# Layer 1's front packed into steps 6 to 13 with its chunk's products starting at step 6, and the adjacency's last 16 rows as one f32r product

## The edit

The last 16 rows of the adjacency are loaded three times, to partitions 0, 32 and 64. From the second chunk of each layer on, ScalarE rounds the three copies to f32r and VectorE (layer 0) or GpSimd (layer 1) replaces the third by what the rounding left out; with the weights laid out in the same way, the three terms of the split product stand side by side in one f32r contraction over 96 partitions. In layer 1 a round's products are turned by six steps: steps 0 to 5 finish chunk f (27 tiles), steps 6 to 15 begin chunk f + 1 (51 tiles), with a number of tiles set for each step. The front of chunk f lies in TensorE's steps 6 to 11 and the other engines' steps 7 to 14; z, the gate and the skip term move to the next round's steps 0 to 2. The diff, cut:

```diff
+THIRD = 32
+THIRDS = 3 * THIRD
...
 FRONT_ACT = ["h", "square", "lnvar", "rstd", "norm", "tail_hi", "tail_lo", "norm_hi", "u0", "u1",
-             "skip0", "skip1", "b_rows", "dbc_hi", "raw0", "abs0", "raw1", "abs1", "dexp", "one_e", "dln", "w_less_1",
-             "gate0", "gate1"]
+             "b_rows", "dbc_hi", "raw0", "abs0", "raw1", "abs1", "dexp", "one_e", "dln", "w_less_1",
+             "skip0", "skip1", "gate0", "gate1"]
 FRONT_DVE = ["scaled", "norm_lo", "dbc_lo", "dt_sum", "dt", "dtu"]
-LAST_FRONT = {5: "norm_lo", 13: "dt_sum", 14: "dtu"}
+LAST_FRONT = {13: "dt_sum", 14: "dtu"}
+TURN = 6
+STEP_TILES = [(5, 0, 0), (0, 4, 0), (5, 0, 0), (5, 0, 0), (0, 4, 0), (4, 0, 0),
+              (1, 4, 0), (0, 2, 3), (5, 0, 0), (4, 0, 0), (2, 1, 0), (4, 1, 0), (6, 0, 0), (6, 0, 0), (6, 0, 0), (6, 0, 0)]
+HEAD = sum(sum(k) for k in STEP_TILES[TURN:])
+HEAD_GROUPS = HEAD // GT
...
-        adjr = both("adjr", [REST, 2, CW])
+        adjr = both("adjr", [THIRDS, 2, CW])
+        rest_parts = both("rest_parts", [THIRDS, CW], F32R)
+        rest_raw = both("rest_raw", [THIRDS, D])
+        rest_w = both("rest_w", [THIRDS, D], F32R)
...
-                    sp.dma_start(adjr[:, par, 0:w], adj_rest[:, c * CW:c * CW + w]).then_inc(rest_in, 16)
+                    settled(sp)
+                    for k in range(3):
+                        sp.dma_start(adjr[k * THIRD:k * THIRD + REST, par, 0:w], adj_rest[:, c * CW:c * CW + w]
+                                     ).then_inc(rest_in, 16)
...
             def one_round(a, f, s, t, par):
-                for g in range(NG):
+                if t is not None:
+                    load_x1(t, par)
+                if f is not None:
+                    for g in range(HEAD_GROUPS, NG):
+                        load_adj(1, f, g, par)
+                for g in range(HEAD_GROUPS):
                     if a is not None:
                         load_adj(1, a, g, 1 - par)
-                    if t is not None and g == 2:
-                        load_x1(t, par)
-                    if t is not None and g == 18:
+                    if t is not None and g == 7:
                         store_out(t, par)
-                    if f is None and s is None and t is None and g == 16:
-
-                        store_x1(NC - 1)
-                        sp.wait_ge(x1_stored, (NC + 1) * 16)
+                if f is None and s is None and t is None:
+                    store_x1(NC - 1)
+                    sp.wait_ge(x1_stored, (NC + 1) * 16)
...
+            def rest_low(f, s, n):
+                behind_drive(s, n)
+                if s is not None:
+                    pool.wait_ge(summed, s * NS + n)
+                pool.wait_ge(rest_hi_ready, f + NC - 1)
+                w = width(f)
+                lo = slice(2 * THIRD, 2 * THIRD + REST)
+                nc.gpsimd.tensor_tensor(rest_parts[lo, 0:w], adjr[lo, f % 2, 0:w], rest_parts[lo, 0:w].bitcast(F32),
+                                        ALU.subtract).then_inc(rest_split, 1)
...
+            def rest_high(c, cc):
+                act.wait_ge(rest_in, 48 * (cc + 1))
+                act.wait_ge(acc_full, cc)
+                w = width(c)
+                nc.scalar.activation(rest_parts[:, 0:w], adjr[:, c % 2, 0:w], ACT.Copy).then_inc(rest_hi_ready, 1)
...
+                    if f is not None and f >= 1 and n == 1:
+                        rest_high(f, f + NC)
+                    if s is not None and n == 0:
+                        w = width(s)
+                        for h in range(HALF):
+                            if s >= 2:
+                                act.wait_ge(projected, s - 1)
+                            nc.scalar.activation(ysum[1 - par][:, h, 0:w], u[1 - par][:, h, 0:w], ACT.Identity,
+                                                 scale=skip_c[:, h:h + 1]).then_inc(front_act, 1)
+                    if s is not None and n == 2:
+                        w = width(s)
+                        for h in range(HALF):
+                            act.wait_ge(front_pe, pe_at(s, f"z{h}"))
+                            if s >= 2:
+                                act.wait_ge(gated, 2 * (s - 1))
+                            nc.scalar.activation(gate[1 - par][:, h, 0:w], misc[h][:, 0:w],
+                                                 ACT.Silu).then_inc(front_act, 1)
+                        nc.scalar.preload_act_table_set(EXP_LN)
                     if f is None:
                         continue
                     w = width(f)
-                    if n == 0:
+                    if n == 7:
                         if f >= 1:
                             act.wait_ge(front_dve, dve_at(f - 1, "dt_sum"))
                         keep_acc(f, f + NC, par, g_s).then_inc(acc_read, 1)
-                    if n == 1:
                         act.wait_ge(front_pe, pe_at(f, "gcn"))
                         nc.scalar.activation(h_s[:, 0:w], misc[0][:, 0:w], ACT.Relu,
                                              bias=gcn_b_c[:, :]).then_inc(front_act, 1)
-                    if n == 2:
+                    if n == 8:
                         act.wait_ge(front_pe, pe_at(f, "centre"))
                         nc.scalar.activation(g_s[:, 0:w], misc[1][:, 0:w], ACT.Square).then_inc(front_act, 1)
-                    if n == 3:
                         act.wait_ge(front_pe, pe_at(f, "var"))
                         nc.scalar.activation(g_s[:, 0:w], misc[0][:, 0:w], ACT.Ln,
                                              bias=eps_c[:, :]).then_inc(front_act, 1)
                         act.wait_ge(front_act, act_at(f, "lnvar"))
                         nc.scalar.activation(g_s[:, 0:w], g_s[:, 0:w], ACT.Exp, scale=-0.5).then_inc(front_act, 1)
...
-                    if n == 5:
+                    if n == 9:
                         act.wait_ge(front_dve, dve_at(f, "scaled"))
...
-                    if n == 7:
+                    if n == 10:
...
-                    if n == 9:
+                    if n == 11:
                         act.wait_ge(front_pe, pe_at(f, "dbc"))
...
-                    if n == 11:
+                    if n == 12:
                         for h in range(HALF):
...
+                    if n == 13:
                         act.wait_ge(front_act, act_at(f, "abs1"))
                         nc.scalar.activation(ta[:, :, 0:w], ta[:, :, 0:w], ACT.Exp, scale=-1.0).then_inc(front_act, 1)
...
+                    if f is not None and n == 9:
+                        w = width(f)
+                        dve.wait_ge(front_act, act_at(f, "norm_hi"))
+                        nc.vector.tensor_tensor(norm_lo[:, PAST:PAST + w], h_s[:, 0:w],
+                                                norm_hi[:, PAST:PAST + w].bitcast(F32), ALU.subtract).then_inc(front_dve, 1)
...
-                    if n == 4:
+                    if n == 8:
                         dve.wait_ge(front_act, act_at(f, "rstd"))
                         nc.vector.tensor_tensor(h_s[:, 0:w], misc[1][:, 0:w], g_s[:, 0:w],
                                                 ALU.mult).then_inc(front_dve, 1)
...
-                    if n == 9:
+                    if n == 11:
                         dve.wait_ge(front_act, act_at(f, "dbc_hi"))
...
+                if first < last == FULL:
+                    if c == 0:
+                        pe.wait_ge(rest_in, 48 * (cc + 1))
+                        if layer == 0:
+                            pe.wait_ge(item_rest_ready, 1)
+                            rest = item_rest[:, :]
+                        else:
+                            pe.wait_ge(node_ready, NC)
+                            rest = node_h[0:REST, FULL * D:(FULL + 1) * D]
+                        nc.tensor.matmul(acc[par][:, 0:w], rest, adjr[0:REST, par, 0:w],
+                                         start=False, stop=True).then_inc(acc_full, 1)
+                    else:
+                        pe.wait_ge(rest_w_ready, layer + 1)
+                        if layer == 0:
+                            pe.wait_ge(rest_lo_ready, c)
+                        else:
+                            pe.wait_ge(rest_split, c)
+                        nc.tensor.matmul(acc[par][:, 0:w], rest_w[:, :], rest_parts[:, 0:w],
+                                         start=False, stop=True).then_inc(acc_full, 1)
...
+                def tiles(n, part):
+                    c, at = (f, HEAD) if n < TURN else (a, 0)
+                    if c is None:
+                        return
+                    first = at + sum(sum(k) for k in STEP_TILES[0 if n < TURN else TURN:n]) + sum(STEP_TILES[n][:part])
+                    products(1, c, par if n < TURN else 1 - par, first, first + STEP_TILES[n][part])
                 for n in range(STEPS):
                     if s is not None:
...
                             spread_c(s, 0, 1 - par)
                         if n + 1 < NS:
                             spread_c(s, n + 1, 1 - par)
+                    tiles(n, 0)
```

(109 more changed lines are left out.)

## What the kernel has to compute

```python
h = jnp.maximum(_layernorm(x), 0.0)                      # x: 10000 x 128, adj: 10000 x 10000, float32
x = x + relu(adj @ (item_feat @ W_item.T + b_item) + (h @ W_user.T + b_user))          # layer 0
h = jnp.maximum(_layernorm(x), 0.0)
h = relu(adj @ h @ gcn_w + gcn_b)                                                      # layer 1
h = (h - mu) * rsqrt(var + eps) * ln_g + ln_b
xz = h @ w_in                                            # 128 -> 2 * 256
xc, z = xz[:, :256], xz[:, 256:]
u = silu(sum(pad(xc)[k:k + L] * conv_w[:, k] for k in range(4)) + conv_b)
dbc = u @ w_xp                                           # 256 -> 8 + 16 + 16
dt = softplus(dbc[:, :8] @ w_dt + b_dt)
hst_t = exp(dt_t * A) * hst_(t-1) + dt_t * B_t * u_t     # 16 states, a scan over the 10000 rows
y = (hst @ C + u * D_skip) * silu(z)
x = x + y @ w_out
```

## The kernel as it stood

| what | before |
|---|---|
| median of 3 runs | 2985.31 us (2984.86 to 2985.37) |
| profiled execution: its time / its span | 2984.21 us / 2982.4 us |
| TensorE busy | 2851.6 us (96%) |
| VectorE busy | 2570.8 us (86%) |
| ScalarE busy | 1812.5 us (61%) |
| GpSimd busy | 891.9 us (30%) |
| DMA, mean | 306 GB/s |

### Its profile

The page is one execution under the profiler, slowest core; times in us unless marked ns, Lnnn a source line. Parts: engine busy times, 40 slices in busy tenths (PEclk is TensorE's granted clock), DMA queues, the critical chain, the costliest instruction groups (busy, mean ns, idle before and its releaser), DMA issues. The chain is left out here.

```text
span 2982.4 us, 29454 instructions
## 1 busy us (share of the span) xinstructions
PE 2851.6 (96%) x9913; PEld 1792.5 (60%) x9913; DVE 2570.8 (86%) x2366; ACT 1812.5 (61%) x2449; POOL 891.9 (30%) x453
## 2 busy tenths in 40 slices
PE   8999999999999999999999999999999999999842
PEld 7788878878887887444555455445554554455521
DVE  7888888888888884049999999999999999999998
ACT  6888888878888885145555455555554555455543
POOL 5100000000000001015445454454544555545554
PEclk9999999999999999999999999999999999999955
DMA  9999999999999999788888888888888888888511
GB/s 341 356 360 361 369 364 359 369 372 356 365 369 362 361 367 328 287 292 295 297 294 293 292 295 292 312 297 297 289 295 289 300 293 309 299 296 275 182 57 38
DMA packets 232333, 911.50 MB, mean 306 GB/s; under 512 B 22131, under 2 KB 84533, under 8 KB 231669
## 3 DMA queue, kind: packets, MB, share of 16 engines
q1 hardware_dynamic: 206708, 825.81, 76.4%
q10 hardware_dynamic: 24704, 82.57, 8.1%
q0 software_dynamic: 768, 1.23, 0.1%
HBM read 898.65 MB, written 10.88 MB: 305 GB/s over the span
## 5 line engine op out<-in xcount | busy, mean ns | idle before, releaser
L1084 PE MATMUL acc<-adjb,node_h 128*128 128x512 f32 (+1 forms) x3120 | 1354.3, 582 | 0.0
L867 DVE TENSOR_TENSOR adj_lo<-adjb,adj_hi 128x1536 fp32r<-128x1536 f32 (+1 forms) x520 | 888.6, 1729 | 186.1 <-ACT adj_hi L578 183.9
L1084 PEld LDWEIGHTS acc<-adjb,node_h 128*128 128x128 f32 x3120 | 591.2, 190 | 660.8 <-issue 644.7
L475 POOL TENSOR_TENSOR ysum<-ysum,weighted 128x1024 f32<-128x1024 f32 (+1 forms) x320 | 738.3, 2307 | 745.1 <-DVE weighted L950 591.2
L578 ACT ACTIVATE adj_hi<-adjb 128x1536 fp32r<-128x1536 f32 (+1 forms) x520 | 745.4, 1451 | 188.2 <-PE acc L1077 115.8
L935 DVE TENSOR_TENSOR_SCAN hist<-decay,state,drive 128x512 f32<-128x512 f32 (+1 forms) x640 | 766.9, 1240 | 2.6 <-ACT decay L636 0.2
L1075 PE MATMUL acc<-adj_hi,item_lo 128*128 128x512 f32 (+1 forms) x1560 | 614.0, 394 | 4.9 <-DVE adj_lo L867 4.6
L1076 PE MATMUL acc<-adj_lo,item_hi 128*128 128x512 f32 (+1 forms) x1560 | 611.0, 392 | 0.0
L636 ACT ACTIVATE decay<-dt,Aneg_c 128x512 f32<-128x512 f32 (+1 forms) x640 | 418.6, 702 | 313.4 <-DVE hist L935 241.1
L1077 PE MATMUL acc<-adj_hi,item_hi 128*128 128x512 f32 (+1 forms) x1560 | 601.3, 385 | 0.0
L919 DVE TENSOR_TENSOR drive<-dtu,b_rep 128x1024 f32<-128x1024 f32 (+1 forms) x320 | 388.3, 1214 | 35.0 <-DVE hist L935 1.4
(11 more groups left out here) (135 smaller groups left out, 1811.5 us busy)
## 6 DMA issues: line engine op xcount, KB each, us to landing
adjb<-in_adj_main SPq DMA_DIRECT2D x988, 768.0 KB, 6.1
b_rep<-b_dram ACTq DMA_DIRECT2D x152, 512.0 KB, 5.7
adjb<-in_adj_last SPq DMA_DIRECT2D x52, 408.0 KB, 4.8
x_in<-in_x SPq DMA_DIRECT2D x19, 256.0 KB, 6.6
x_dram<-x_s SPq DMA_DIRECT2D x19, 256.0 KB, 6.7
x_in<-x_dram SPq DMA_DIRECT2D x19, 256.0 KB, 7.2
out_rows<-x_in SPq DMA_DIRECT2D x19, 256.0 KB, 5.7
node_h<-in_featT SPq DMA_DIRECT2D x3, 1280.0 KB, 9.0
```

Of the source, the lines that this page charges most:

```text
L475: nc.gpsimd.tensor_tensor(y, y, weighted[m % 2][:, :, 0:w], ALU.add).then_inc(summed, 1)
L867: nc.vector.tensor_tensor(adj_lo[:, slot, :, 0:w], adjb[:, slot, :, 0:w], adj_hi[:, k % SPLIT, :, 0:w].bitcast(F32), ALU.subtract).then_in ...
L1084: ins = nc.tensor.matmul(acc[par][:, 0:w], node_h[:, cols], adjb[:, slot, j, 0:w], start=(t == 0), stop=False)
```

## Measured

Slower: a run takes 1.6% more time than it did.

The changed kernel took 3033.01 us (median of 4 runs, 3031.13 to 3033.76) beside 2985.09 us for the kernel before: a ratio of 1.016, with a 95% interval of 1.0142 to 1.0177. It is 48 us slower, 1.6%. The profiled execution has a span of 3031.6 us.

A forecast was written before the change was run, and what follows sets the result against it. TensorE set the pace before; in layer 1 the front's chain, making VectorE wait, would set it after. 2985 - 9 (layer 0) - 24 (start) + 59 (17 rounds) = about 3010 us; predicted 3008, range 2960 to 3032.

The forecast's parts named there:

- the front's chain: Layer 1, from scan 6 to dt: ScalarE 2.4 us, TensorE about 33, ScalarE about 8; 43 us in all.
- The sum: Steady layer 1 round: 43 us of chain against VectorE's 38 us, so VectorE waits about 5 us every round.
- its own round, put at 83.8 us: Layer 1: VectorE's own work per round, about 83.8 us, to which the wait of about 5 us was added.
- the round would be 88.8 us, 59 us more in all: Layer 1: a round takes 88.8 us instead of 85.35, in 17 rounds 59 us more.
- the f32r product in layer 0, put at 9 us: Layer 0: f32r replaces the float32 last-rows product, about 19 times 0.5 us, some 9 us saved.
- the 0.65 to 0.8 us: TensorE, per chunk: saving from a float32 last-rows product of about 1.06 us becoming an f32r one of about 0.23.
- the start of layer 1, put at 24 us: Before the first scan: 27 tiles at 0.87 us leave the pipeline's start, so the weighting comes about 24 us sooner.
- The way to the other side: Layer 1: chain shorter than added up, rounds stay at TensorE's 84.7 us, kernel ends at 2940 us; faster given 0.20.

## Review

### Why the prediction was right about the chain and wrong about the size

The forecast was 3008 us, with 2960 to 3032; measured were 3033.01 us.

- **Main cause.** The packed front made a chain that begins with scan 6 on VectorE, goes through ScalarE's decays and copy of acc, TensorE's gcn (the front's first product) and the products behind it, and comes back to VectorE as dbc, where VectorE waited 3.45 us. TensorE stood idle for 3.55 us in front of gcn in nearly every round, and its granted clock fell, so the chain itself became longer. A round took 90.85 us in place of 85.35. Moving ScalarE's copy of acc one step ahead, and nothing else, brought the round to 86.38 us and the kernel from 3033 to 2957.95 us; putting four tiles ahead of gcn gave 86.39 us and 2959.25 us.
- **Right: that the front's chain, not TensorE's work, would set the round.** The sum was 43 us of chain against 38 us of VectorE's own work, and a loss of 3.45 us a round. With the clock held up by fourteen products ahead of gcn that nobody reads, the round was 88.66 us, 3.31 us more than before. That the two sizes agree so well is partly luck. With the clock held up the chain from the end of scan 6 to dt took 41.9 us and not 43, and VectorE waited 4.4 us a round and not 5; its own round, put at 83.8 us, was 84.2 us.
- **Wrong: that the round would be 88.8 us, 59 us more in all.** The sum priced all of TensorE's products as the kernel before showed them, where the clock read 1.00, and had no term for what a gap in TensorE's stream does to the clock. In a steady round (gcn at 2029.33 us) the granted clock was 0.50 for the 1.86 us of gcn and 0.84 for the next 4.31 us, 1.2 GHz and a mixture of 1.2 and 2.4. This term was missing: 2.19 us a round, about 37 us of the kernel, as the run with the fourteen products shows (2996.07 us). The Trainium skill, page "TensorE: Matmul & The Clock Gate", section "HAM oscillation — how this bites in real kernels", tells of a loop in which a wait in each pass makes TensorE start at half rate in each pass, and prices it at the throttled time times the share of the clock that is missing. The trace agrees: 1.86 times 0.50 and 4.31 times 0.16 are 1.62 us in that round, and by the rows of the products it lost 1.0 us in gcn and 0.7 us in the four tiles. With the clock held up the forecast of 3008 us would have been 12 us too high, so its other errors, taken together, worked against the missing term: layer 0 gave 17 us in place of 9, and the seventeen rounds from the first dtu on cost 50 us in place of 59, mainly since the first of them had taken 92.81 us before and not 85.35.
- **Wrong in place: where VectorE would wait.** The chain was followed to dt, with the wait counted there. VectorE waited earlier on the same chain, in the same round 1.15 us for the layer norm's scale, 0.71 us for c_all and 3.45 us for dbc_parts, and by then dt came in time (ScalarE's logarithm ended at 2070.84 us, VectorE began at 2070.87).
- **Too small: the f32r product in layer 0, put at 9 us.** It took 1.0 us off each chunk (57.72 to 56.72 us), and layer 0 ended 16.8 us sooner. The forecast took 0.5 us a chunk in place of the 0.65 to 0.8 us that it had worked out, since the DMA queues stood at 0.97; they went to 0.98 from 200 to 1080 us, and TensorE stayed busy for all of it. The 0.65 to 0.8 us were too little as well, as the float32 product also widened the spacing around it: from the last f32r product ahead of it to the second one behind it took 1.71 us (261.89 to 263.60 us in the kernel before), and 0.69 us with the f32r product (260.73 to 261.42 us in the changed one). With the float32 product put back into the changed kernel, and its f32r operations gone, the time was 3047.6 us, 14.6 us more.
- **Somewhat too large: the start of layer 1, put at 24 us.** Layer 0 and the start together were put at 33 us; the first dtu came 36.3 us sooner, of which 16.8 us are layer 0's and 19.5 us the start's. That the two together come out close is luck, as their errors cancel in part.
- **The way to the other side** was that rounds stay at TensorE's 84.7 us and the kernel ends at 2940 us. It did not come about here, and even with either repair (four tiles ahead of gcn, or the copy of acc a step sooner) a round is 86.4 us, 1.0 us more than before; VectorE still waits 1.7 us for dbc_parts (1.2 us before). The repaired kernels gain some 25 us on the one before: about 41 us in layer 0, the start and the first round, less 16.5 us in the steady rounds.

### What to carry to other kernels

When work is packed closer, follow one datum around all engines and compare that loop with the busiest engine's own time over the same stretch: here 43.5 us passed from the end of scan 6 to dt, and VectorE's own work in that time was 38.2 us, though no engine's own work filled the round. Where two engines pace each other in program order, look at what stands ahead of the operation that hands over; one copy moved by a step was worth 75 us. And when a sum leaves TensorE idle, add what the clock costs behind the gap: here 2.2 us a round with a gap of 3.55 us, on the chain that was already the longest.

### What the runs showed of the hardware

- TensorE's clock fell around gaps of 3.55 us, and with the float32 last-rows product put back around gaps of 2.79 us as well (gcn again 1.87 us to the next start). It stayed at 1.00 behind shorter idle times: 0.3 us with fourteen unread products ahead of gcn, 0.6 us with four tiles moved ahead of gcn, 1.2 us with the copy of acc a step sooner, and one of 1.47 us in the first round with the float32 product put back.
- The reading did not fall at the same place in each round. In the round with gcn at 2029.33 us the gap read 0.98 and gcn 0.50. In the round with gcn at 1846.65 us the last 1.75 us of the gap already read 0.50; in the one with gcn at 2574.03 us, behind the same gap, gcn still had the full clock and took 0.96 us, and the tiles behind it were slow (busy time of each engine, granted clock, DMA share, GB/s):

```profile
1844.90:1846.65 1.75, 0.00 (x1) 0.00 (x1) 1.75 (x2) 1.70 (x4) 0.00 (x0) 0.50 0.61 192
...
2574.03:2575.30 1.27, 1.27 (x3) 0.68 (x4) 1.27 (x2) 0.10 (x1) 0.73 (x1) 1.00 0.63 232
```

- What the low clock cost was not the same in each round: the four tiles behind gcn are recorded with 4.08 to 5.74 us in the 16 steady rounds, in place of 3.60, and the rounds went from 89.95 to 91.96 us. With the gap filled by the fourteen products the rounds lay within 0.4 us of each other (88.58 to 88.93).
- Products at the low clock count as busy (gcn at 2029.33 us is busy for all of its 1.86 us at 0.50), so TensorE's busy share of 94% does not show the slow products. The Trainium skill, page "Trainium Kernel Development and Optimization", section "Performance Expectations", calls matmul busy time a bad measure of the distance to the limit, since products are pipelined; here too the starts told what the share did not.
